# Moving an SBUF-to-SBUF turn copy to the GpSimd queue, with a fourth gather slot, in an eight-core DLRM kernel

### What does this kernel compute?

```python
def _cin(x, Ws, bs):          # x: (B, 32 fields, 32)
    B, F, D = x.shape
    h = x
    directs = []
    n_layers = len(Ws)
    for i, (W, b) in enumerate(zip(Ws, bs)):      # O = 128, 128, 1
        O = W.shape[0]
        H = h.shape[1]
        z = jnp.einsum('bhd,bmd,ohm->bod', h, x, W.reshape(O, H, F))
        z = jax.nn.relu(z + b[None, :, None])
        if i < n_layers - 1:
            half = O // 2
            h, direct = (z[:, :half, :], z[:, half:, :])
        else:
            direct = z
        directs.append(direct)
    return jnp.sum(jnp.concatenate(directs, axis=1), axis=-1)
...
h = jnp.concatenate([z, dense_ctx], axis=1)
h = jnp.maximum(h @ W_top1 + b_top1, 0.0)
h = jnp.maximum(h @ W_top2 + b_top2, 0.0)
y = h @ W_top3
```

### What does the change do?

The turn copy of steps 1 to 8 is issued from POOL's queue, and only that of step 0 stays on SyncE's. In POOL's program the copy of step s-2 stands ahead of the gathers of step s. `gath` has four slots in place of three, so the gathers of step s wait for the layer 2 product of step s-4 where they waited for that of step s-3. ACT finishes layer 0 after the third unit behind its end, not the second. The load of `w1` stands behind the first store, and that of `w2q` behind the first far loads.

```diff
--- before.py
+++ after.py
@@ -138,10 +138,10 @@
         return next(q for q, (layer, step, at, n, _) in enumerate(SEQ)
                     if (layer, step) == (1, s) and at <= tile < at + n)
 
-    RING, NRAW = [4, 4], 3
+    RING, NRAW, NGATH = [4, 4], 3, 4
 
     LOW_AFTER = 1
-    ACT_Z0, ACT_Z1, ACT_R, ACT_SUM = 2, 3, 6, 6
+    ACT_Z0, ACT_Z1, ACT_R, ACT_SUM = 3, 3, 6, 6
     CHUNKS = [rows // J for rows in R]
     PE_G, PE_S = 2, 3
     DVE_V, DVE_R = 5, 11
@@ -162,7 +162,7 @@
 
         ids_sb = sb("ids_sb", [P, 1 + GATHERS], i32)
         rows_sb = sb("rows_sb", [P, GATHERS], i32)
-        gath = sb("gath", [P, 3, G_ROWS * D])
+        gath = sb("gath", [P, NGATH, G_ROWS * D])
         xs = sb("xs", [P, 2, NEAR * W])
         xh = sb("xh", [P, NEAR * W])
         y = sb("y", [P, 2, W])
@@ -225,12 +225,13 @@
         top_in = sem("top_in")
         zsx_clear = sem("zsx_clear")
         rows_ready = sem("rows_ready")
-        gathered = [sem(f"gathered_{n}") for n in range(3)]
+        gathered = [sem(f"gathered_{n}") for n in range(NGATH)]
         scratch_in = [sem("scratch_in_even"), sem("scratch_in_odd")]
         y_in = [sem("y_in_even"), sem("y_in_odd")]
         fold_in = [sem("fold_in_even"), sem("fold_in_odd")]
         x_in = [[sem(f"x{i}{i + 1}_in_{n}") for i in range(0, NX, 2)] for n in ("even", "odd")]
         h_in = [sem("h_turned_in_even"), sem("h_turned_in_odd")]
+        first_h_in = sem("first_h_turned_in")
         wf_step = sem("wf_step")
         w0_ready = sem("w0_ready")
         w_cut = sem("w_cut")
@@ -317,6 +318,16 @@
         def wait_fold(engine, s):
             engine.wait_ge(fold_in[s % 2], 16 * loads(s))
 
+        def turn_h(queue, s):
+
+            queue.wait_ge(h_ready, 2 * (s + 1))
+            if s == 0:
+                queue.wait_ge(h_first_half, 2)
+            w = WIDE[s]
+            for to, first, n in ((0, TURN, P - TURN), (P - TURN, 0, TURN)):
+                queue.dma_start(hs[to:to + n, s % 2, 1, 0:w], hs[first:first + n, s % 2, 0, 0:w])\
+                    .then_inc(h_in[s % 2] if s else first_h_in, 16)
+
         block = ctx.enter_context(nc.Block())
 
         @block.sync
@@ -324,14 +335,11 @@
             sp.dma_start(ids_sb[:, :], ids).then_inc(ids_in, 16)
             for to, src in ((const_sb[:, :], const), (bias_sb[:, :], bias)):
                 sp.dma_start(to, src).then_inc(small_in, 16)
-            sp.wait_ge(w0_in, 16 * 4)
-            sp.dma_start(w1_sb[:, :, :], w1).then_inc(w1_in, 16)
-            sp.dma_start(w2q_sb[:, :, :], w2q).then_inc(w2_in, 16)
 
 
             def store_fields(s):
                 slot = s % 2
-                sp.wait_ge(gathered[s % 3], 16 * sum(GROUPS[s % 3:s + 1:3]))
+                sp.wait_ge(gathered[s % NGATH], 16 * sum(GROUPS[s % NGATH:s + 1:NGATH]))
                 if s >= 2:
                     if s > 2:
                         wait_y(sp, s - 2)
@@ -340,8 +348,10 @@
                         wait_x_pair(sp, s - 2, pair)
                 qw = WIDE[s] // J
                 for c in range(copies(s)):
-                    sp.dma_start(fields_at(s, c * F, [(qw, P), (1, qw)]), gath[:, s % 3, 0:qw])\
+                    sp.dma_start(fields_at(s, c * F, [(qw, P), (1, qw)]), gath[:, s % NGATH, 0:qw])\
                         .then_inc(scratch_in[slot], 16)
+                if s == 0:
+                    sp.dma_start(w1_sb[:, :, :], w1).then_inc(w1_in, 16)
                 sp.wait_ge(scratch_in[slot], stored_copies(s))
 
 
@@ -372,22 +382,13 @@
                 sp.dma_start(xf[:, s % 2, :, 0:hw], fields_at(s, 0, [(hw, P), (F // 2 * w, 2), (1, hw)]))\
                     .then_inc(fold_in[s % 2], 16)
 
-            def turn_h(s):
-
-                sp.wait_ge(h_ready, 2 * (s + 1))
-                if s == 0:
-                    sp.wait_ge(h_first_half, 2)
-                w = WIDE[s]
-                for to, first, n in ((0, TURN, P - TURN), (P - TURN, 0, TURN)):
-                    sp.dma_start(hs[to:to + n, s % 2, 1, 0:w], hs[first:first + n, s % 2, 0, 0:w])\
-                        .then_inc(h_in[s % 2], 16)
-
             def load_far(s):
                 for i in range(NEAR, NX, 2):
                     load_x_pair(s, i)
 
             store_fields(0)
             load_far(0)
+            sp.dma_start(w2q_sb[:, :, :], w2q).then_inc(w2_in, 16)
             for s in range(STEPS):
                 if s + 1 < STEPS:
                     store_fields(s + 1)
@@ -395,8 +396,8 @@
                     load_x_pair(s + 1, 0)
                     load_fold(s + 1)
                     load_x_pair(s + 1, 2)
-                turn_h(s)
                 if s == 0:
+                    turn_h(sp, 0)
                     load_far(1)
                 if s >= 2:
                     load_far(s)
@@ -422,17 +423,21 @@
             pool.wait_ge(rows_ready, 1)
 
             for s in range(STEPS):
-                slot = s % 3
+                slot = s % NGATH
                 if s == 2:
                     pool.wait_ge(x_selected, 2)
-                if s >= 3:
-                    pool.wait_ge(scratch_in[(s - 3) % 2], stored_copies(s - 3))
-                    pool.wait_ge(v_done, s - 2)
+                if s > 2:
+                    turn_h(pool, s - 2)
+                if s >= NGATH:
+                    pool.wait_ge(scratch_in[s % 2], stored_copies(s - NGATH))
+                    pool.wait_ge(v_done, s - NGATH + 1)
                 for g in range(GROUPS[s]):
                     at = FIRST[s] // J + g
                     nc.gpsimd.indirect_dma_start(
                         gath[:, slot, g * D:(g + 1) * D], None, table,
                         bass.IndirectOffsetOnAxis(rows_sb[:, at:at + 1], 0)).then_inc(gathered[slot], 16)
+            for s in (STEPS - 2, STEPS - 1):
+                turn_h(pool, s)
 
         @block.scalar
         def _(act):
@@ -600,7 +605,7 @@
 
             def factors(q):
                 layer, s, at, n, _ = SEQ[q]
-                slot, nth = s % 2, s // 2 + 1
+                slot = s % 2
                 t, i = divmod(at, NX) if layer else (0, x_of(at))
                 if is_fold(q):
                     wait_fold(dve, s)
@@ -617,7 +622,7 @@
                     if s == 0:
                         dve.wait_ge(h_first_half, 2)
                 elif layer:
-                    dve.wait_ge(h_in[slot], 32 * nth)
+                    dve.wait_ge(h_in[slot] if s else first_h_in, 32 * loads(s) if s else 32)
                 elif i == 0:
                     wait_y(dve, s)
                 if i >= NEAR or not layer:
@@ -661,7 +666,7 @@
                 if s:
                     dve.wait_ge(s_done, s)
                 qw = WIDE[s] // J
-                nc.vector.tensor_tensor(v2[:, 0:qw], G[:, 0:qw], gath[:, s % 3, 0:qw], ALU.mult).then_inc(v_done, 1)
+                nc.vector.tensor_tensor(v2[:, 0:qw], G[:, 0:qw], gath[:, s % NGATH, 0:qw], ALU.mult).then_inc(v_done, 1)
 
 
             def last_direct():
```

### What does the profiler show before the change?

How to read it: one execution, slowest core, us unless ns; L and a number is a source line. 1 busy time by engine, 2 the same in 40 slices (tenths; PEclk the granted TensorE clock), 3 DMA queues, 4 the chain that set the end, 5 groups by cost and what they waited for, 6 DMA issues and landing times.

```text
span 374.0 us, 3354 instructions; the slowest of 8 cores (349.0 to 374.0 us)
## 1 busy us (share of the span) xinstructions
PE 322.4 (86%) x920; PEld 173.5 (46%) x920; DVE 270.0 (72%) x248; ACT 192.9 (52%) x697; POOL 103.9 (28%) x69
## 2 busy tenths in 40 slices
PE   1789996974998799877989499899989699899997
PEld 0543443431545455443545255464546255455575
DVE  3059859355968699749949499489977596699930
ACT  3043227324443596437754294648664484568531
POOL 5462028003840087006810087006810000000000
PEclk9899996996999999996999879999989789999997
DMA  5579280397017950594029801594149600610000
GB/s 110 154 175 317 69 305 10 90 314 258 9 47 202 367 154 11 143 352 170 7 46 337 277 11 7 148 347 171 7 118 322 227 0 1 222 59 0 3 0 0
DMA packets 17701, 52.03 MB, mean 139 GB/s; under 512 B 3137, under 2 KB 8786, under 8 KB 13970
## 3 DMA queue, kind: packets, MB, share of 16 engines
q1 hardware_dynamic: 14914, 49.83, 40.1%
q0 software_dynamic: 2048, 1.05, 3.1%
q10 hardware_dynamic: 720, 0.93, 1.2%
HBM read 44.53 MB, written 3.08 MB: 127 GB/s over the span
## 4 chain that ended last, share of the span: by engine, by line
DMA 30%; PE 20%; POOL 19%; issue 8%; SPq 7%; DVE 5%; ACT 2%; POOLq 1%; DVEq 0%; ACTq 0%
DMA hs<-hs 20%; POOL gath L433 19%; PE Z_even L764 7%; DMA gath<-table,rows_sb 7%; PE Z_odd L764 5%; DMA fields_scratch<-gath 3%; SPq L366 3%; PE Z L764 3%; PE Z_even L819 2%; DVE low L651 2%; DVE plain L642 1%; SPq L343 1%; SPq L382 1%; DVE raw L642 1%; SPq L372 1%
## 5 line engine op out<-in xcount | busy, mean ns | idle before, releaser
L433 POOL DMA_INDIRECT gath<-table,rows_sb x64 | 103.2, 1612 | 165.0 <-DVE v L664 115.5
L469 ACT ACTIVATE high<-raw 128x1024 fp32r<-128x1024 f32 (+2 forms) x61 | 60.7, 995 | 109.8 <-DVE raw L642 109.2
L651 DVE TENSOR_TENSOR low<-raw,high 128x1024 fp32r<-128x1024 f32 x53 | 65.0, 1226 | 28.8 <-ACT high L469 28.8
L764 PE MATMUL Z_even<-plain,w_sb 128*128 128x512 f32 x168 | 82.1, 628 | 0.6 <-DVE plain L642 0.6
L642 DVE TENSOR_TENSOR plain<-xs,hs 128x1024 f32<-128x1024 f32 (+2 forms) x45 | 59.9, 1338 | 7.6 <-ACT hs L478 5.5
L764 PE MATMUL Z_odd<-plain,w_sb 128*128 128x512 f32 x132 | 64.1, 624 | 0.0
L764 PE MATMUL Z<-plain,w_sb 128*128 128x512 f32 x128 | 60.7, 614 | 1.2 <-issue 0.6
L642 DVE TENSOR_TENSOR raw<-xh,hs 128x1024 f32<-128x1024 f32 x39 | 46.9, 1219 | 3.9 <-DMA hs<-hs 3.7
L764 PEld LDWEIGHTS Z_even<-plain,w_sb 128*128 128x128 f32 x168 | 33.0, 200 | 35.5 <-issue 33.2
L506 ACT ACTIVATE direct<-direct 128x32 f32<-128x32 f32 x224 | 47.6, 214 | 0.2
L506 ACT ACTIVATION_READ_ACCUMULATOR direct<-direct 128x1 f32 x224 | 41.7, 186 | 0.0
(11 more groups left out here) (81 smaller groups left out, 273.2 us busy)
## 6 DMA issues: line engine op xcount, KB each, us to landing
xs<-fields_scratch SPq DMA_DIRECT2D x14, 1024.0 KB, 7.4
xh<-fields_scratch SPq DMA_DIRECT2D x14, 1024.0 KB, 15.6
y<-fields_scratch SPq DMA_DIRECT2D x7, 512.0 KB, 4.6
xf<-fields_scratch SPq DMA_DIRECT2D x7, 512.0 KB, 9.9
fields_scratch<-gath SPq DMA_DIRECT2D x21, 128.0 KB, 1.8
hs<-hs SPq DMA_DIRECT2D x7, 384.0 KB, 11.3
xh<-fields_scratch SPq DMA_DIRECT2D x4, 512.0 KB, 5.9
gath<-table,rows_sb POOLq DMA_INDIRECT x64
```

The lines of the kernel that those rows point to most:

```text
L433: nc.gpsimd.indirect_dma_start(gath[:, slot, g * D:(g + 1) * D], None, table, bass.IndirectOffsetOnAxis(rows_sb[:, at:at + 1], 0)).then_in ...
L469: nc.scalar.activation(to, src, ACT.Copy).then_inc(high_done, 1)
L651: nc.vector.tensor_tensor(low[:, place, 0:w], raw[:, of, 0:w], high[:, place, 0:w].bitcast(f32), ALU.subtract).then_inc(low_done, 1)
L764: last = nc.tensor.matmul(Z[:, cols], weights, features[:, cols], start=(at + k == 0), stop=end and k == len(passes) - 1)
```

### How long did it take before?

| | before |
|---|---|
| median of 3 runs | 373.36 us (372.62 to 386.21) |
| profiled execution, its own time | 375.83 us |
| span of the profiled core (core 2, the slowest) | 374.0 us |
| spans of all eight cores | 349.0 to 374.0 us, granted clock 0.976 to 0.936 |
| PE busy | 322.4 us (86%) |
| DVE busy | 270.0 us (72%) |
| ACT busy | 192.9 us (52%) |
| POOL busy | 103.9 us (28%), all but 0.7 us of it issuing gathers |
| POOL's idle time before gathers that `v`, the layer 2 product of DVE, ended | 115.5 us in 5 waits |
| turn copy `hs<-hs`, the larger piece of a step (384 KB), issue to landing | 11.3 us |
| the same in the 16-row steps (192 KB) | 4.5 us |

### What did the forecast say?

TensorE, stalled and half-clocked behind the late copy, was taken as the bound: 41.0 us less 4.8 and 2.6 leaves 33.6; six periods give at most 44, four fifths taken, 35 us, so 338 us, range 326 to 355.

### What happened to the run time?

Change in run time: -11.1%.

The changed kernel took 341.92 us as the median of ten runs, against 375.04 us for the kernel before beside it; the lowest five of the ten took 331.07 to 333.87 us. The ratio of the two is 0.889, with a 95% interval of 0.884 to 0.894, which is faster by 11%. (In the other five runs, 349.97 to 366.15 us, the cores of one die or both had a lower granted clock; the ratio leaves such runs out and the median doesn't, so the undisturbed time is near 0.889 x 374 = 332.5 us.)

What follows compares the result with a forecast made beforehand.

Steps and rivals of the forecast that it cites:

- The wait for the copy goes in nearly every step: DVE's wait for the turned copy, 33.7 us in seven waits, was expected to vanish in nearly every step.
- The copy leaves early enough on POOL's queue: Issued from POOL's queue, the turned copy was to go out about 5 us earlier than on SyncE's.
- store and loads would also move ahead of it: The fourth slot frees the gathers from the layer 2 product, so the next step's store and loads precede the copy.
- 14 us from readiness to first use: Layer 0's output is ready at 149.7 us, DVE first needs the copy at 163.5; 14 us lie between.
- The copy takes 11.3 us even among the loads: The turned copy was taken to need 11.3 us among the loads, less than the 14 us available.
- The stall costs twice, once as a wait and once as half clock: Per period, TensorE's wait behind the copy costs about 4.8 us, and its half clock afterwards 2.6 us.
- A period of 33.6 us and six periods that gain: The 41.0 us period loses 4.8 us of wait and 2.6 of half clock, leaving 33.6, in six periods.
- The floor of 32.1 us for TensorE: TensorE's 34.66 us of work in the period read, less 2.6 of half clock, bounds a period at 32.1.
- A fifth of the gain returns as short waits, so 35 us: Some of at most 44 us was to return as waits on `high`, `low` and slots; four fifths were taken, 35 us.
- The full 44 us: The most that six periods were expected to give, before the discount for returning short waits.
- ACT's later turn is worth about 1 us either way: ACT finishing layer 0 later, together with the later `w1`, was put at about 1 us either way.
- The weight loads: small, as forecast: The later load of `w1`, together with ACT's later turn, was put at about 1 us either way.

### Why was the prediction right, and which of its steps missed?

**The main cause.** The old period of 41 us was set by a loop of DMA and POOL work, and the fourth gather slot by itself opens it. The gathers of a step waited for the layer 2 product of the step three before it; store and loads waited for the gathers; the copy stood behind them on SyncE's queue and landed 12.7 us after it was issued; and the next layer 2 product waited, on DVE, for that copy. The change cuts the loop in two places, by the fourth slot and by the queue of the copy, and with it cut, and ACT's order changed, TensorE sets the period, 34.1 us.

That shows in four runs. With three gather slots and the copy on SyncE's queue, and ACT's later turn and the moved weight loads kept, the kernel took 379.7 us, 2% more than before. With the fourth slot alone added to the old kernel it took 347.9 us against 373.1. With the change but for the queue it took 339.2 us, and with the change but for the slot, 346.3, both against 374.2. Each cut alone brings most of the gain. The slot on top of the queue adds 8 to 14 us. What the queue adds on top of the slot is 3 to 7 us by the medians, and nothing in a period: with the copy on SyncE's queue and TensorE at full clock the period was 34.1 us as well. The copy, issued behind loads that are long done, then landed in 3.5 us instead of 11.3.

The second cause is ACT's order: with its later turn alone undone the kernel took 351.8 us, so 17 us hang on it, with the loop cut. (The 42 us between the spans are those of the slowest core, where the copy came every 41.1 us. On the fastest core the same loop took 38.7 us, and its span fell by 18 us only, from 349.0 to 330.6.)

**The wait for the copy goes in nearly every step: right.** On the profiled core it goes in all steps from the fourth on. DVE waited for it 33.7 us in seven waits before, and 13.0 us in three after, all of them in the first three steps.

**The copy leaves early enough on POOL's queue: right.** It was issued 0.3 us after layer 0's relus, where it had gone out some 5.7 us late. The forecast that store and loads would also move ahead of it was right, too: the store was issued 16 us behind the copy and 18 us ahead of the next one. The forecast gave the copy 14 us from readiness to first use. It had 10.4 us (179.7 to 190.1), in part because DVE's wait for ACT in between fell from 2.8 to 0.5 us, and that was still enough.

**The copy takes 11.3 us even among the loads: right where the loads stand just ahead of it, too long where they don't.** In the third step of the changed kernel POOL issued it behind 5 MB of loads, and it landed 12.5 us later (75.3 to 87.8), while DVE waited 7.0 us. In the later periods it had landed within 10.1 us, and with the slot or the queue alone undone its median was 3.7 and 3.5 us. The Trainium skill says, in "DMA: Bandwidth & Descriptors", section "Issuing engines are not separate DMA queues", that DMAs of all issuing engines run on the same 16 DMA engines and interleave. The 12.5 us agree with it: on POOL's queue a copy behind these loads is no quicker than the 11.3 us it took on SyncE's.

**The stall costs twice, once as a wait and once as half clock: right in four of six periods.** Behind the stall that was read, TensorE ran at a granted clock of 0.52 for 6.8 us, near its 1.2 GHz level. Behind the six stalls from the third step on, the granted clock of the next 7 us was 0.60, 1.00, 0.52, 0.54, 1.00 and 0.57. DVE's waits for the copy there were 8.4, 2.9, 5.6, 5.6, 1.6 and 6.1 us, so behind the two shortest the clock stayed full. After, every window between 95 and 300 us shows 1.00, its 2.4 GHz level. TensorE's busy time fell from 322.4 to 306.0 us with the same 920 matmuls.

**A period of 33.6 us and six periods that gain: nearly right.** The period was 34.1 us, 6.9 less than 41.0, and six times 6.9 is 41.4, against a span that is 42.1 us shorter. The floor of 32.1 us for TensorE was 2 us too low: busy throughout and at full clock, it takes 34.1. The five windows it was read from, 157.0 to 198.0 us, don't hold a whole period of work. From there to the same place in the next step it is 43.4 us (157.0 to 200.4), with 37.06 us of TensorE in place of 34.66; less the 2.6 of half clock, that is a floor of 34.5. The period ahead of it (128.03 to 169.10), all at full clock, has 34.73 us of TensorE. So the sum of 33.6 came out near 34.1 in part by luck: it took 7.4 us off a mean period of 41, but the period with the 5.6 us stall and the half clock was 43.4 long, and others lost less.

**A fifth of the gain returns as short waits, so 35 us: wrong.** Nothing returned; TensorE was busy without a gap from 95 to 300 us. The full 44 us would have been close: the span fell by 42.1. This discount is what puts the forecast of 338 us some 5 us above the undisturbed time. It was a guess, with no row behind it.

**ACT's later turn is worth about 1 us either way: wrong, by a factor of 17.** With it alone undone, the kernel took 17 us more, 12 of them in the six periods. ACT stood at the head of layer 0's relu waiting for TensorE, up to 5.9 us at a time, then gave three relus (3.4 us), while the rounding that DVE needed stood behind them. One unit later in ACT's order, the relus have less to wait for (3.9 us in six periods against 20.3), and the rounding goes first. The Trainium skill, in "TensorE: Matmul & The Clock Gate", section "Architectural detail: the array is 16× 32×32, not 1× 128×128", calls ACT's queue strictly first in, first out, and the trace agrees: the rounding began at 184.7 us, right after the last relu, though its input was ready while ACT waited. The row for it was there before the change: DVE idled 28.8 us in nine waits for ACT's rounding, 5.1 us of it (190.3 to 195.3 us) inside the period that the forecast read, and the forecast counted only the copy's wait. That was luck: its total is close because the wait for ACT, for which it had no term, was removed by the same change. With the loop open and ACT's order as it was, a period took 36.2 us, not 33.6, and the kernel 347.9 us.

**The weight loads: small, as forecast.** With them back in the old place the kernel took 336.1 us, 0.898 of the kernel before against 0.889 for the whole change. That is 3 us, but its two cores at full clock were no longer than theirs in the changed kernel (322.3 and 331.6 us against 330.6 and 331.6), so even the sign is open. In the changed kernel the second store goes out later (23.2 us against 18.1), and yet it and the kernel before reach the end of the third step's wait for the copy at the same time, 87.8 and 87.9 us.

### What carries over to other kernels?

Look in the chain of waits for a piece that comes back once per period; if the pieces between two of its visits hold nothing of the busiest engine, as here nothing of TensorE or ACT and 0.4 us of DVE, the period is a loop through buffers and queues, and one more slot or another queue at a single place in it can free most of it. Two cuts of one loop are not to be added up, and neither is an improvement outside the loop to be judged while the loop stands: with the loop in place, ACT's reordering together with the moved weight loads brought nothing (379.7 us against 373.1), and without it ACT's reordering was worth 17 us. Read a period between two visits of the same instruction, since a window of the mean length can miss 2 us of work. In an engine that works in order, put an instruction that must wait for another engine behind those whose inputs are ready.

### What did the runs show of the hardware?

A copy of 384 KB from SBUF to SBUF took 3.5 us from issue to landing, as a median, where the loads ahead of it were done (with the fourth slot and the copy on SyncE's queue), and 11.3 us where 3 MB of loads had been issued just ahead of it.

Issuing the gathers got cheaper once they moved: 64 of them took POOL 79.8 us (1246 ns each) where they took 103.2 us (1612 ns each) before. In the old place some single gathers took 3.03 us, and in the new one none took more than 1.99. With only the fourth slot added they took 98.8 us, and with the change but for the slot 92.7. No run isolates the cause.

All eight cores had TensorE busy in all of 95 to 300 us in the changed kernel, at a granted clock of 1.00, and the spread between their spans fell from 25 us (349.0 to 374.0) to 7.5 us (324.4 to 331.9), with the granted clocks of the whole span within 0.974 to 0.984, where they had been within 0.936 to 0.976. With the stalls gone, the slowest core is hardly slower than the others.
